# A projection by seven products of halves on pairs of row tiles

### Which function is being tuned?

```python
h = max(layernorm(x), 0)
Wh = h @ W                                     # W: 1024 x 1024; Wh is split in 16 heads of 64
e = leaky_relu(Wh1 + Wh2, 0.2)                 # Wh1, Wh2: Wh of a head with the halves of a; one number a row
att = softmax(where(adj == 0, -9e15, e)) * adj
out = x + elu(att @ Wh)
```

### Which lines change?

Rows are now taken two tiles at a time, and a pair goes through one step. The pair's h is a matrix of 2 x 2 blocks (A11, A12, A21, A22: tile by column half), and so is W (B11 to B22). Seven products of a block of h's side with a block of W's side, of 4 row chunks and one column half each, take the place of eight. Four of the blocks on h's side are sums (F4 to F7), which GpSimd forms in float32; four on W's side are sums that VectorE forms once. ScalarE copies partial results from one PSUM bank to another, where TensorE goes on accumulating, and VectorE makes the last two sums. Every one of the seven blocks is split and transposed. GpSimd adds x to the output, and ScalarE counts the neighbours. The banks of agg and the tile z now have one slot each, and g lies in PSUM. The removed lines are left out, but for the loop of the projection.

```diff
-                    for c in range(KC):
 ...
-                        for h_part, w_part in ((0, w_hi), (0, w_lo), (1, w_hi)):
-                            for half in range(HALVES):
-                                last = pe.matmul(acc[:, k % 2, half, :], hT[:, k % 2, h_part, c, :],
-                                                 w_part[:, c, half * BANK:(half + 1) * BANK],
-                                                 start=(c == 0 and h_part == 0 and w_part is w_hi),
-                                                 stop=(c == KC - 1 and h_part == 1))
 ...
+A12, A11, A22, F7, F5, F4, F6 = range(7)
+M1, M5, M6, M2, M7, M3, M4 = range(7)
 ...
+        m_hi = sb("m_hi", [P, PRODUCTS, KH, BANK], F16)
+        m_lo = sb("m_lo", [P, PRODUCTS, KH, BANK], F16)
 ...
+        blocks = sb("blocks", [P, PRODUCTS, BANK], F32)
+        blocks_lo = blocks[:].bitcast(F16).rearrange("p s n -> p (s n)")
+        blocks_hi = sb("blocks_hi", [P, PRODUCTS, BANK], F16)
+        hT_hi = sb("hT_hi", [P, PRODUCTS, KH, P], F16)
+        hT_lo = sb("hT_lo", [P, PRODUCTS, KH, P], F16)
 ...
+        right = sb("right", [P, 2, BANK], F32)
 ...
+        z = sb("z", [P, D], F32)
 ...
+        u_left = ps("u_left", [P, 2, BANK], F32)
+        t_left = ps("t_left", [P, BANK], F32)
+        mixed = ps("mixed", [P, BANK], F32)
+        agg = ps("agg", [P, 2, BANK], F32)
+        g = ps("g", [P, D], F32)
 ...
+        B21, B22 = w_stage[:, 0:KH, 0:BANK], w_stage[:, 0:KH, BANK:D]
+        B11, B12 = w_stage[:, KH:KC, 0:BANK], w_stage[:, KH:KC, BANK:D]
 ...
+        m_source = {M1: B11, M5: sum_m5, M6: sum_m6, M2: B21, M7: sum_m7, M3: B22, M4: sum_m4}
 ...
+                def turn_blocks(i, k, slots, hi_ready, lo_ready, read, turned):
+                    first, last = slots
+                    queue_ready()
+                    sp.wait_ge(hi_ready, done(run, i, k))
+                    if k >= 1:
+                        sp.wait_ge(read, done(run, i, k - 1))
+                    sp.dma_start_transpose(
+                        hT_hi[:, first:last, :, :].rearrange("p s c r -> p (s c) r"),
+                        blocks_hi[:, first:last, :].rearrange("p s n -> p (s n)")).then_inc(turned, 16)
+                    queue_ready()
+                    sp.wait_ge(lo_ready, done(run, i, k))
+                    sp.dma_start_transpose(
+                        hT_lo[:, first:last, :, :].rearrange("p s c r -> p (s c) r"),
+                        blocks_lo[:, 2 * first * BANK:2 * first * BANK + (last - first) * BANK]).then_inc(turned, 16)
 ...
+                def sum_blocks(i, k):
+                    pool.wait_ge(sig.y_ready, done(run, i, k, 2))
+                    if k >= 1:
+                        pool.wait_ge(sig.sums_turned, done(run, i, k - 1, 32))
+                    pool.tensor_tensor(blocks[:, F5:F4 + 1, :], blocks[:, F7:F7 + 1, :].to_broadcast([P, 2, BANK]),
+                                       blocks[:, A11:A22 + 1, :], ALU.subtract).then_inc(sig.summed, 1)
+                    pool.wait_ge(sig.summed, done(run, i, k, SUM_OPS) - 2)
+                    pool.tensor_tensor(blocks[:, F6, :], blocks[:, F4, :], blocks[:, A11, :], ALU.subtract).then_inc(
+                        sig.summed, 1)
+                    pool.wait_ge(sig.summed, done(run, i, k, SUM_OPS) - 1)
+                    pool.tensor_tensor(blocks[:, F7, :], blocks[:, F6, :], blocks[:, A12, :], ALU.add).then_inc(
+                        sig.summed, 1)
 ...
+                def add_x(i, k, t):
+                    pool.wait_ge(sig.elu_ready, tile_done(run, i, k, t))
+                    pool.tensor_tensor(x_ring[:, k % RING, t, :], x_ring[:, k % RING, t, :], z[:, :], ALU.add).then_inc(
+                        sig.sum_ready, 1)
 ...
+                def step(i, k):
+                    if live(k - 2):
+                        denominators(i, k - 2)
+                    if live(k - 3):
+                        add_x(i, k - 3, 1)
+                    if live(k + 1):
+                        sum_blocks(i, k + 1)
+                    if live(k + 2):
+                        layer_norm_scale(i, k + 2)
+                    if live(k - 1):
+                        row_limits(i, k - 1)
+                        if not run.exact:
+                            check_adj(i, k - 1)
+                    if live(k - 2):
+                        add_x(i, k - 2, 0)
+                    if live(k - 1):
+                        exponents(i, k - 1)
 ...
+                def seed_t(i, k):
+                    act.wait_ge(sig.p1_done, done(run, i, k))
+                    if k >= 1:
+                        act.wait_ge(sig.c11_scored, done(run, i, k - 1))
+                    act.activation(t_left[:, :], u_left[:, k % 2, :], ACT.Copy).then_inc(sig.t_seeded, 1)
+                def copy_p5(i, k):
+                    act.wait_ge(sig.p5_done, done(run, i, k))
+                    if k >= 1:
+                        act.wait_ge(sig.right_scored, done(run, i, k - 1))
+                    act.activation(right[:, 0, :], mixed[:, :], ACT.Copy).then_inc(sig.p5_copied, 1)
+                def seed_mixed(i, k):
+                    act.wait_ge(sig.p6_done, done(run, i, k))
+                    act.wait_ge(sig.p5_copied, done(run, i, k))
+                    act.activation(mixed[:, :], u_left[:, k % 2, :], ACT.Copy).then_inc(sig.mixed_seeded, 1)
 ...
+                            act.activation(adj_b[:, 0, t, :], adj_in[:, t, :], ACT.Copy,
+                                           accum_out=cnt[:, s, t:t + 1]).then_inc(sig.adj_ready, 1)
 ...
                 def step(i, k):
+                    if live(k + 1):
+                        normalise_t(i, k + 1)
+                        if k == -1:
+                            normalise_u(i, 0)
+                            t_split_hi(i, 0)
+                            m_split_hi(M1)
+                            m_split_hi(M5)
+                            sums_split_hi(i, 0)
+                            m_split_hi(M6)
+                            m_split_hi(M2)
+                            rest_split_hi(i, 0)
+                            m_split_hi(M7)
+                            return
+                    if live(k):
+                        seed_t(i, k)
                     if live(k - 2):
+                        softmax_exp(i, k - 2)
                     if live(k - 3):
+                        elu_exp(i, k - 3, 1)
                     if live(k):
+                        copy_p5(i, k)
+                    if live(k + 1):
+                        normalise_u(i, k + 1)
+                    if live(k):
+                        seed_mixed(i, k)
+                    if k == 0:
+                        m_split_hi(M3)
+                        m_split_hi(M4)
+                    if live(k + 1):
+                        t_split_hi(i, k + 1)
+                    if live(k):
+                        c11_hi(i, k)
+                    if live(k + 1):
+                        sums_split_hi(i, k + 1)
+                    if live(k - 1):
+                        convert_adj(i, k - 1)
+                    if live(k + 1):
+                        rest_split_hi(i, k + 1)
+                    if live(k - 2):
+                        elu_exp(i, k - 2, 0)
+                    if live(k):
+                        right_hi(i, k)
+                        c21_hi(i, k)
 ...
+                def split_lo(slots, ready):
+                    first, last = slots
+                    dve.tensor_tensor(
+                        blocks_lo[:, 2 * first * BANK:2 * first * BANK + (last - first) * BANK],
+                        blocks[:, first:last, :].rearrange("p s n -> p (s n)"),
+                        blocks_hi[:, first:last, :].rearrange("p s n -> p (s n)"), ALU.subtract).then_inc(ready, 1)
 ...
+                def add_c22(i, k):
+                    dve.wait_ge(sig.p7_done, done(run, i, k))
+                    dve.wait_ge(sig.p5_copied, done(run, i, k))
+                    dve.tensor_tensor(right[:, 1, :], u_left[:, k % 2, :], right[:, 0, :], ALU.add).then_inc(
+                        sig.c22_added, 1)
+                def add_c12(i, k):
+                    dve.wait_ge(sig.p3_done, done(run, i, k))
+                    dve.tensor_tensor(right[:, 0, :], mixed[:, :], right[:, 0, :], ALU.add).then_inc(sig.c12_added, 1)
 ...
+                def scale_rows(i, k, t, agg_done):
+                    dve.wait_ge(agg_done, done(run, i, k))
+                    if t == 0:
+                        dve.wait_ge(sig.factor_ready, done(run, i, k))
+                    if 2 * k + t >= 1:
+                        dve.wait_ge(sig.sum_ready, tile_done(run, i, k, t) - 1)
+                    dve.tensor_tensor(z[:, :].rearrange("p (h f) -> p h f", f=F),
+                                      agg[:, :, :].rearrange("p a (h f) -> p (a h) f", f=F),
+                                      factor[:, k % 2, t, :].unsqueeze(2).to_broadcast([P, H, F]),
```

(199 more changed lines are left out.)

972 lines of the change are left out of this document (521 added, 451 removed).

### Where does the old version spend its time?

How to read it: one execution, slowest core, us unless ns; L and a number is a source line. 1 busy time by engine, 2 the same in 40 slices (tenths; PEclk the granted TensorE clock), 3 DMA queues, 4 the chain that set the end, 5 groups by cost and what they waited for, 6 DMA issues and landing times. The chain is left out here.

```text
span 1806.1 us, 28323 instructions
## 1 busy us (share of the span) xinstructions
PE 1770.0 (98%) x8193; PEld 801.6 (44%) x8193; DVE 1411.5 (78%) x2459; ACT 868.8 (48%) x1289; POOL 624.1 (35%) x1803
## 2 busy tenths in 40 slices
PE   5999999999999999999999999999999999999996
PEld 2444444444444444444444444444444444444442
DVE  6887778778877787787778777877877887778767
ACT  4454445444544454454445444544544454445443
POOL 1233333333333333333333333333333333333322
PEclk9999999999999999999999999999999999999998
DMA  7566556545555555555545545555555555555542
GB/s 224 123 149 139 150 132 151 155 131 139 145 153 131 145 142 149 131 148 151 137 134 149 153 132 140 145 151 131 148 147 142 133 148 149 139 137 145 154 108 101
DMA packets 392597, 257.90 MB, mean 143 GB/s; under 512 B 342192, under 2 KB 342192, under 8 KB 392368
## 3 DMA queue, kind: packets, MB, share of 16 engines
q1 hardware_dynamic: 391344, 252.76, 53.6%
q10 hardware_dynamic: 1152, 4.19, 0.6%
HBM read 105.91 MB, written 67.11 MB: 96 GB/s over the span
## 5 line engine op out<-in xcount | busy, mean ns | idle before, releaser
L806 PE MATMUL acc<-w_hi,hT 128*128 128x512 f16 x4064 | 1063.1, 379 | 0.0
L806 PEld LDWEIGHTS acc<-w_hi,hT 128*128 128x128 f16 x4064 | 397.4, 98 | 479.7
L806 PE MATMUL acc<-w_lo,hT 128*128 128x512 f16 x2032 | 604.3, 379 | 0.0
L823 PE MATMUL agg<-wh,adjT 128*128 128x512 f16 x2048 | 462.6, 379 | 3.9 <-DMA adjT<-adj_b 3.9
L479 ACT ACTIVATE wh<-acc 128x512 f16<-128x512 f32 x256 | 138.8, 594 | 549.7 <-PE acc L806 549.7
L632 DVE BATCH_NORM_STATS2 stats<-x_ring 128x6 f32<-128x512 f32 x256 | 164.6, 685 | 247.9 <-DMA x_ring<-in_x 209.9
L823 PEld LDWEIGHTS agg<-wh,adjT 128*128 128x128 bf16 x2048 | 200.5, 98 | 245.7 <-DMA adjT<-adj_b 4.8
L806 PEld LDWEIGHTS acc<-w_lo,hT 128*128 128x128 f16 x2032 | 198.7, 98 | 239.9
L440 ACT ACTIVATE g<-z 128x1024 f32<-128x1024 f32 x128 | 135.3, 1057 | 341.9 <-DVE z L611 341.9
L344 POOL TENSOR_TENSOR var_eps<-mv,eps_col 128x1 f32<-128x1 f32 x128 | 25.4, 198 | 672.0 <-DVE mv L636 672.0
L583 DVE SCALAR_TENSOR_TENSOR wh<-acc,wh 128x512 f16<-128x512 f32 x256 | 165.0, 686 | 94.6 <-ACT wh L479 76.2
(11 more groups left out here) (58 smaller groups left out, 1002.5 us busy)
## 6 DMA issues: line engine op xcount, KB each, us to landing
x_ring<-in_x SPq DMA_DIRECT2D x128, 512.0 KB, 4.0
out<-out_sb SPq DMA_DIRECT2D x128, 512.0 KB, 4.5
adj_ring<-in_adj SPq DMA_DIRECT2D x128, 256.0 KB, 2.9
wh<-in_L_gnn_W ACTq DMA_DIRECT2D x8, 512.0 KB, 10.1
hT<-h SPq DMA_TRANSPOSE x129, 4.5
adjT<-adj_b SPq DMA_TRANSPOSE x128, 2.5
a_sb<-in_L_gnn_a SPq DMA_DIRECT2D x1, 1024.0 KB, 6.0
```

The source lines that it names most:

```text
L806: last = pe.matmul(acc[:, k % 2, half, :], hT[:, k % 2, h_part, c, :], w_part[:, c, half * BANK:(half + 1) * BANK], start=(c == 0 and h_pa ...
L823: last = pe.matmul(agg[:, k % 2, half, :], adjT[:, k % 2, adj_part, c, :], wh[:, k // JC % 2, part, c, half * BANK:(half + 1) * BANK], sta ...
```

### How fast was the old version?

| | |
|---|---|
| time, median of 3 | 1808.65 us |
| the profiled execution's own time | 1807.9 us |
| its span | 1806.1 us |
| granted TensorE clock, mean | 0.997 |
| ScalarE (ACT) busy | 868.8 us, 48% of the span |
| GpSimd (POOL) busy | 624.1 us, 35% |
| share of the DMA engines, loads, stores and transposes | 53.6% |
| TensorE's largest wait: the first transposed h | 19.0 us, once |

### What did the forecast say?

TensorE was taken to bound the kernel before and after, at 25.06 us a pair. 1808.65 - 165.9 (fewer matmuls) + 13 (start) + 12 (end) + 6 (steady waits) = 1674 us, range 1652 to 1735.

### What happened to the run time?

Change in run time: -2.5%.

The changed kernel takes 1762.33 us (median of 4 runs, 1761.02 to 1763.85), the kernel before on the same chip 1808.56 us: ratio 0.9745, 95% interval 0.9729 to 0.9762, faster by 46.2 us. The profiled execution's span is 1762.0 us. The time lies above the range of the prediction.

A forecast was written before the change was run, and what follows sets the result against it.

The forecast's parts named there:

- twelve matmuls fewer a pair: TensorE: 116 matmuls for 128 a pair at 216.0 ns each, over 64 pairs, a saving of 165.9 us.
- the start: Before the first pair is through, seven weight blocks, four of them sums, must be formed: about 13 us more.
- the end: Last four tiles go one at a time through scaling, exponential and addition, with one aggregation bank and one z: 12 us.
- steady waits: Allowance for waits in the steady run of pairs: some 6 us.
- found room: Other engines must fit into 25.06 us a pair; VectorE estimated at 21.6 us, 3.5 us to spare.
- off the path: GpSimd's 4096 columns a pair, at half VectorE's speed, take some 10 us and do not set the time.
- a slower way: Chain through single buffers, transposes included, does not close within 25.06 us; at 28.0 us a pair, 1853 us; slower 0.06.

The follow-up runs named there:

- two other edits: Changed kernel with one trip of the loop, GpSimd's sums ahead of the addition of x, and the early transpose: 1773.04 us (0.9814).
- the kernel with the ELU sooner: Changed kernel with VectorE's ELU of the tile of three pairs before moved ahead of the C21 scores and row factors: 1754.73 us (0.9699).

### Why was the prediction wrong?

**The main cause was seen: twelve matmuls fewer a pair.** The forecast was 165.9 us less for 767 matmuls fewer at 0.216 us, and in the kernel after a matmul still adds 0.216 us wherever TensorE is not held up. With twelve matmuls a pair put back, and no work added on the other engines, the kernel took 1871.4 us, 63 us more than the kernel before. The kernel after is 46.2 us faster because these 166 us are more than the 121 that the rest of the change costs; the forecast had allowed 31 for it, 13 at the start, 12 at the end and 6 of steady waits.

**The step that failed: GpSimd "off the path", and so 6 us of steady waits.** The prediction added up each engine's work in a pair, set it beside the 25.06 us of TensorE's 116 matmuls, and found room. The sizes were near. VectorE was put at 21.6 us a pair and was busy for 20.9 (1103.1 us in 52.7 pairs). GpSimd's wide passes were put at some 10 us and take 10.5 (2.36, 3.26, 2.35, 1.27 and 1.27). But busy times of engines may be set side by side only where buffers let them run side by side. Here z has one slot, so that scaling, exponential, ELU and addition of x wait for one another, and the sums stand behind the addition on GpSimd: a ring of 25.52 us through VectorE, GpSimd and ScalarE, closed without a pause, where TensorE needs 25.06. In the five early pairs a further pass of 2.27 us over the weights makes it 27.7. The middle, from 100 to 1600 us, lost 61 us more than before. By the trace some 37 of them are this ring's, 13 in the five early pairs and 23 or so in the others; the other 24 are the loop's jumps, told below.

What shows the ring: with the addition of x to the odd tiles cut to one column (2.2 us of GpSimd a pair, that part of the addition left out) and the loop in one trip, the time was 1699.0 us, where the one trip alone gave 1745.1; TensorE then ran at 25.04 us a pair. Taking 1.85 us out of VectorE's part by an earlier ELU did not open the ring (7.6 us less, most pairs still 25.7 us), since small VectorE passes moved beside GpSimd's and grew by 2.2 us. A second slot of z was not tried, so that what the single slot costs by itself is not shown.

**Not thought of: the loop's jump back.** With the loop in one trip instead of four the kernel took 1745.1 us, 17.2 less. At each of the three jumps VectorE had stood twice and ScalarE once, 3.8 to 5.8 us each time, with no wait to explain it, and the pair took 7.5 to 8.8 us longer. VectorE had such gaps in the kernel before too, one every eight tiles:

```profile
DVE stats L632 <- issue: 37.8, 11, 3.7
```

But TensorE's waits there were 22.9 us in all, none from this. That the second slots of agg and of the products' banks carried it over is likely and not shown; of them the change has kept only those of u_left. The Trainium skill, "Runtime: NRT & Kernel Launch", Instruction fetch mechanics, says that a taken branch to a target outside the loaded window must fetch it before execution goes on; the gaps that vanish with the jumps agree.

**The start, put at 13 us, cost 39.** The direction was right. TensorE's first matmul came at 24.9 us, where it had come at 19.0. Then it stood 5.7 us for the transposed sums, 6.8 for a copy by ScalarE and 6.5 for a sum by VectorE, which the forecast had not counted. After each of these three the next nine or ten matmuls came 0.43 us apart, at a granted clock of 0.50, the lower level of 1.2 GHz (36.2 to 39.6, 52.9 to 56.4 and 66.8 to 70.3 us), before they came 0.216 apart. The 6.8 us come from the order in SyncE's queue: the transposes of the first pair's last two blocks stand behind a load that waits 9.6 us, until VectorE has read the scores' vector a, at 43.2 us. With that transpose ahead of the load (beside two other edits) this wait was gone, and TensorE had made 217 matmuls by 100 us where it had made 186 with one trip alone, 6.7 us' worth. The rest of the start was not tested.

**The end, put at 12 us, cost 21.** With one trip and the odd tiles' addition cut to one column the end lost 31.5 us (97.4 us less 305 matmuls), 15 more than before the change. So the estimate was near; what the other 6 us are is not shown, beyond the ring's share and the last addition, which that kernel mostly leaves out.

**The sum.** The forecast was 1674. With ring and jumps gone the kernel took 1699.0, 25 more: 39 for 13 at the start, 15 for 12 at the end, 3 for 6 between. The ring, with the odd tiles' addition put back in one trip, adds 46.1, the jumps 17.2 more: 1762.3. How much falls to each of these two depends on which goes first. The prediction had named a slower way, that the chain through the single buffers does not close within 25.06 us. That was the right mechanism; it had been given 2.9 us a pair, about what the five early pairs lost (2.6), where the others lost 0.5.

### What carries over to other kernels?

When one engine's work is cut, add up the passes round each buffer that has one slot, over all engines and in the order of their queues: the longest ring can be the new bound, however idle each engine looks. Slots that are given up for room may also have carried stalls that nobody saw: before the change the gaps of 3 to 4 us at the loop's jumps never reached TensorE. An edit that shortens a ring can lengthen another through a queue that works in order, or move a small pass under a long one.

### What did the runs show of the hardware?

VectorE and GpSimd held each other up at single instructions. GpSimd's 2-column mean_neg took 1.21 us from 1448.63, until VectorE's pass of 1448.56 to 1449.78 over two SBUF tiles was over, and 0.19 us in the kernel with the ELU sooner, where no such pass ran beside it; its addition of x took 3.26 us for the even tiles, beside VectorE's pass at L850 over two SBUF tiles, and 2.36 us for the odd ones. The other way round, VectorE's e_lr of 32 columns took 2.39 us beside GpSimd's sum with the ELU sooner, and 0.18 us in the kernel after. The Trainium skill, "SBUF — State Buffer", Who interferes with whom, says that a VectorE instruction with two SBUF inputs contends with a GpSimd instruction that reads SBUF, and that "Issue order, not op shape, decides who blocks." This case's traces agree, in both directions: in each of these the one that started first kept its usual length.
